# A recommender with gathers, one-hot lookups and two layers: TensorE's stages in another order, words of two tiles together, one field's one-hots on ScalarE

**Trace summary.** How to read it: one execution, slowest core, us unless ns; L and a number is a source line. 1 busy time by engine, 2 the same in 40 slices (tenths; PEclk the granted TensorE clock), 3 DMA queues, 4 the chain that set the end, 5 groups by cost and what they waited for, 6 DMA issues and landing times.

```text
span 482.9 us, 13888 instructions
## 1 busy us (share of the span) xinstructions
PE 422.4 (87%) x5590; PEld 363.7 (75%) x5590; DVE 401.8 (83%) x755; ACT 193.9 (40%) x420; POOL 342.5 (71%) x363
## 2 busy tenths in 40 slices
PE   0305948999999999999999999999999999999997
PEld 0104837888888798888878888887888888788876
DVE  6469889799897979989797998979799897979651
ACT  0742755415253441525344152534415253441533
POOL 5777777777777777777777777777777777777500
PEclk9999998999999999999999999999999999999999
DMA  5964251111111111111111111011011111010000
GB/s 177 368 204 128 62 158 17 16 30 17 31 16 32 15 13 30 14 29 14 30 13 14 30 13 30 13 30 14 13 30 14 29 14 25 13 14 14 13 3 1
DMA packets 26504, 21.04 MB, mean 44 GB/s; under 512 B 12993, under 2 KB 25329, under 8 KB 26353
## 3 DMA queue, kind: packets, MB, share of 16 engines
q1 hardware_dynamic: 14768, 14.60, 9.8%
q0 software_dynamic: 11488, 6.09, 9.5%
q10 hardware_dynamic: 224, 0.03, 0.0%
HBM read 20.66 MB, written 0.02 MB: 43 GB/s over the span
## 4 chain that ended last, share of the span: by engine, by line
PE 74%; DVE 10%; ACT 9%; issue 4%; DMA 2%; SPq 1%; ACTq 0%; DVEq 0%
PE pt L800 19%; PE pf L753 16%; PE pf L754 15%; PE pt L732 10%; PE pt L810 5%; ACT weight L876 4%; PE pw L720 4%; PE pt L792 3%; DVE picked L551 2%; DVE own_rest L512 2%; PE pt L739 1%; PE pw L773 1%; DMA vb_sb<-in_video_b 1%; ACT title_sums L884 1%; ACT own_high L892 1%
## 5 line engine op out<-in xcount | busy, mean ns | idle before, releaser
L388 POOL DMA_INDIRECT rows<-in_table,fslot x359 | 342.3, 953 | 113.2 <-issue 108.2
L753 PE MATMUL pf<-own_high,q_hot 128*128 128x462 f32 x399 | 155.4, 389 | 4.0 <-DVE picked L551 4.0
L754 PE MATMUL pf<-own_rest,q_hot 128*128 128x462 f32 x399 | 148.6, 373 | 0.0
L876 ACT ACTIVATE weight<-pw 128x784 f32<-128x784 f32 x128 | 102.2, 868 | 27.7 <-PE pw L720 26.8
L800 PEld LDWEIGHTS pt<-xt,w_sb 128*128 128x128 f32 x840 | 94.9, 192 | 5.8 <-ACT xt L917 5.8
L800 PE MATMUL pt<-xt,w_sb 128*128 128x128 f32 x840 | 97.8, 277 | 0.9 <-ACT xt L917 0.5
L753 PEld LDWEIGHTS pf<-own_high,q_hot 128*128 128x128 f32 x399 | 75.0, 188 | 16.5 <-DVE picked L551 7.2
L754 PEld LDWEIGHTS pf<-own_rest,q_hot 128*128 128x128 f32 x399 | 75.3, 189 | 7.2
L502 DVE TENSOR_TENSOR lo_hot<-lo,beside 128x2048 bf16<-128x2048 bf16 x64 | 77.6, 1212 | 0.0
L551 DVE SCALAR_TENSOR_TENSOR picked<-cand_of,ocand,pf 128x462 f32<-128x462 f32 x57 | 39.3, 690 | 43.2 <-PE pf L754 43.1
L720 PEld LDWEIGHTS pw<-hi_part,lo_hot 60*128 60x128 bf16 x2048 | 32.3, 94 | 44.7 <-DVE hi_part L505 19.7
(11 more groups left out here) (108 smaller groups left out, 280.7 us busy)
## 6 DMA issues: line engine op xcount, KB each, us to landing
rows<-in_table,fslot POOLq DMA_INDIRECT x359, 2.4
piece<-in_own_table SPq DMA_DIRECT2D x10, 231.0 KB, 4.1
q_row<-q_rows SPq DMA_DIRECT2D x15, 128.0 KB, 3.1
xt<-in_own_table SPq DMA_DIRECT2D x7, 231.0 KB, 3.8
w_sb<-in_w SPq DMA_DIRECT2D x1, 1536.0 KB, 9.7
h<-in_own_table SPq DMA_DIRECT2D x6, 231.0 KB, 4.2
weight<-in_video_t SPq DMA_DIRECT2D x1, 1024.0 KB
scaled<-in_own_table SPq DMA_DIRECT2D x4, 231.0 KB
```

Source lines behind the costliest of these rows:

```text
L388: pool.indirect_dma_start(out=rows[s][:, f, :], out_offset=None, in_=table, in_offset=bass.IndirectOffsetOnAxis(ap=fslot[s][:, f:f + 1], a ...
L753: nc.tensor.matmul(pcand, hot[:, j, :], own_high[k][:, j, :], start=(j == 0), stop=False)
L754: last = nc.tensor.matmul(pcand, hot[:, j, :], own_rest[k][:, j, :], start=False, stop=(j == JS - 1))
L876: nc.scalar.activation(weight[:, :, first_item:first_item + n * GI].rearrange("p h (n i) -> p i h n", i=GI), pw[:, 2 * half:2 * half + 2, ...
```

**Starting point.**

| what | value |
|---|---|
| median of 3 runs | 485.27 us (485.11 to 486.13) |
| profiled execution | 484.76 us, span 482.9 us |
| PE busy | 422.4 us, 87% of the span, 5590 matmuls |
| DVE busy | 401.8 us, 83%, 755 instructions |
| ACT busy | 193.9 us, 40%, 420 instructions |
| POOL busy | 342.5 us, 71%, 363 instructions |
| chain that ended last | PE 74%, DVE 10%, ACT 9%, issue 4%, DMA 2% |

**Reference program.**

```python
idx = Xi[:, :, 0]
fm_first_order = first_tables[f_idx, idx] * Xv                 # 26 x 12500
emb = second_tables[f_idx, idx] * Xv[:, :, None]               # 26 x 12500 x 32
sum_sq = jnp.sum(emb, axis=1) ** 2
sq_sum = jnp.sum(emb * emb, axis=1)
fm_second_order = 0.5 * (sum_sq - sq_sum)
title_emb = jnp.sum(title_table[title_feature] * title_value[:, :, None], axis=1)   # 6250 x 32
video_emb = video_feature @ video_W.T + video_b
deep_emb = jnp.concatenate([emb.reshape(B, F * E), title_emb, video_emb], axis=1)
x = relu(relu(deep_emb @ W1 + b1) @ W2 + b2)
total = fm_first_order.sum(1) + fm_second_order.sum(1) + x.sum(1) + bias[0]
```

**Modification.** TensorE's order in a tile: the fold of title t goes from the end of the iteration before to behind the first products; the first candidate stage has four pieces instead of three; the first layer waits for the two halves of xt one after the other; the second layer goes ahead of candidates 2; title is done in two halves around candidates 3.

VectorE prepares the words of two tiles at once, in every second tile, and no longer makes the one-hots of own field 1. ScalarE makes those: for each of 7 pieces |q - q_of|, and then relu(1 - distance) over all. ScalarE also does the halves of its weight copies in another order among the copies of title and xt. In the prologue the weight copies go ahead of the splitting of pieces, products no longer wait for the title table, and ScalarE runs one small activation early. In the last tile one transpose goes earlier.

```diff
-A_STAGES = [range(0, 3), range(3, JS)]
+A_STAGES = [range(0, 4), range(4, JS)]
+WORDS = 2 * GROUPS
+TITLE_STAGES = [range(0, HI // 2), range(HI // 2, HI)]
...
 # VectorE, prologue
-            words(0, 0, 1)
-            one_hots(0, [0, 1])
-            for n in range(0, 5):
-                subtract_high(n)
+            words(0)
+            spread_words(0)
+            one_hots(0, 0, [0, 1])
             dve.wait_ge(index_loaded, 16)
             other_slots()
             own_rows()
             prepare(1, 1)
-            for n in range(5, 9):
+            one_hots(0, 0, [2])
+            for n in range(0, 2):
                 subtract_high(n)
-            one_hots(0, [2])
-            for n in range(9, EARLY):
+            one_hots(0, 0, [3])
+            for n in range(2, JS):
                 subtract_high(n)
-            one_hots(0, [3])
-            words(1, 1, 1)
-            one_hots(1, [0])
...
             own_one_hots(1, 1, 0)
-            one_hots(1, [1])
-            own_one_hots(1, 1, 1)
+            one_hots(0, 1, [0])
+            for n in range(JS, EARLY):
+                subtract_high(n)
+            one_hots(0, 1, [1])
...
 # VectorE, tile
                 fields(u, s, prepared=True)
-                one_hots(t + 1, [2])
+                one_hots(u + s, 1 - s, [2])
                 look_up(t + 1, 1 - s, 0)
-                if splitting:
-                    for n in range(EARLY, EARLY + JS):
-                        subtract_high(n)
-                else:
+                split(0, LATE_SLOTS)
+                if not splitting:
                     own_one_hots(t + 1, 1 - s, 2)
-                one_hots(t + 1, [3])
-                words(t + 2, s, u + 2)
+                if s == 0:
+                    words(u + 1)
+                one_hots(u + s, 1 - s, [3])
+                split(LATE_SLOTS, 2 * LATE_SLOTS)
+                if s == 0:
+                    spread_words(u + 1)
                 look_up(t + 1, 1 - s, 1)
-                if splitting:
-                    for n in range(EARLY + JS, len(PIECES)):
-                        subtract_high(n)
-                else:
+                if not splitting:
                     own_one_hots(t + 1, 1 - s, 3)
-                one_hots(t + 2, [0])
+                second_bias(t, ph2, h2_summed, t + 1)
+                one_hots(u + 1, s, [0])
+                split(2 * LATE_SLOTS, 2 * JS)
                 if not splitting:
                     look_up(t + 1, 1 - s, 2)
-                second_bias(t, ph2, h2_summed, t + 1)
...
                 own_one_hots(t + 2, s, 0)
-                one_hots(t + 2, [1])
+                one_hots(u + 1, s, [1])
                 if not splitting:
                     look_up(t + 1, 1 - s, 3)
-                own_one_hots(t + 2, s, 1)
...
 # TensorE, tile
                 products(t + 1, 0)
+                fold_title(t)
                 candidates(t + 1, 0, A_STAGES[0])
                 products(t + 1, 1)
...
                 candidates(t + 1, 0, A_STAGES[1])
-                pe.wait_ge(xt_ready, 2 * t + 2)
                 for m in range(KH):
                     for k in range(KB):
+                        if m == 0 and k in (0, FPB):
+                            pe.wait_ge(xt_ready, 2 * t + (1 if k == 0 else 2))
                         last = nc.tensor.matmul(ph1[:, m, :], w1_sb[:, k, m * P:(m + 1) * P], xt[s][:, k, :],
...
                 products(t + 1, 3)
-                if 2 in own:
-                    candidates(t + 1, 2, range(JS))
                 pe.wait_ge(h1_ready, t + 1)
                 for k in range(KH):
                     last = nc.tensor.matmul(ph2, h1[s][:, k, :], w2_sb[:, k, :], start=(k == 0), stop=(k == KH - 1))
                 last.then_inc(h2_summed, 1)
+                if 2 in own:
+                    candidates(t + 1, 2, range(JS))
+                title(t + 1, TITLE_STAGES[0])
                 if 3 in own:
                     candidates(t + 1, 3, range(JS))
-                title(t + 1)
+                title(t + 1, TITLE_STAGES[1])
                 if before_last:
                     share_transposes(0)
                     share_transposes(1)
                     pe.wait_ge(share_xt_ready, 2)
-                else:
-                    fold_title(t + 1)
...
 # TensorE, last tile and prologue
+                share_transposes(2)
                 for n, (a, b) in enumerate(SHARES[1:], 1):
-                    if n + 1 < len(SHARES):
-                        share_transposes(n + 1)
+                    if n == len(SHARES) - 1:
+                        share_transposes(n)
...
-            pe.wait_ge(title_loaded, 32)
             pe.wait_ge(video_ready, B // VCHUNK)
             for c in range(CHUNKS):
                 products(0, c)
-            title(0)
-            fold_title(0)
+            pe.wait_ge(title_loaded, 32)
+            title(0, range(HI))
...
 # ScalarE
+            def own_one_hots(t, s, loads):
+                act.wait_ge(q_loaded[s], 16 * loads)
+                behind = own_of(t - 1)
+                if behind:
+                    act.wait_ge(candidates_summed[behind[-1]], turn(t - 1, behind[-1]))
+                for j in range(JS):
+                    nc.scalar.activation(q_hot[1][:, j, :], q_row[s][:, 1, :], ACT.Abs,
+                                         bias=q_minus[:, j:j + 1]).then_inc(apart_ready, 1)
+                act.wait_ge(apart_ready, JS * turn(t, 1))
+                nc.scalar.activation(q_hot[1][:], q_hot[1][:], ACT.Relu, bias=1.0,
+                                     scale=-1.0).then_inc(q_hot_ready[1], 1)
...
             def tile(u, s):
                 t = 2 * u + s
-                for c in range(AHEAD):
-                    weights(t + 1, c)
+                weights(t + 1, 0, [0])
+                title(t, s)
+                weights(t + 1, 0, [1])
+                weights(t + 1, 1, [0])
                 act.wait_ge(transposed, 2 * t + 1)
                 nc.scalar.activation(xt[s][:, 0:FPB, :], pt[0][:], ACT.Copy).then_inc(xt_ready, 1)
+                weights(t + 1, 1, [1])
                 act.wait_ge(transposed, 2 * t + 2)
...
-                if isinstance(t, int) and t == 0:
-                    for n in range(EARLY, EARLY + JS):
-                        high_part(n)
+                own_one_hots(t + 1, 1 - s, u + 1)
+                high_parts(0, LATE_SLOTS)
                 act.wait_ge(h1_summed, t + 1)
...
                 weights(t + 1, 2)
-                if isinstance(t, int) and t == 0:
-                    for n in range(EARLY + JS, len(PIECES)):
-                        high_part(n)
+                high_parts(LATE_SLOTS, 2 * LATE_SLOTS)
                 weights(t + 1, 3)
+                high_parts(2 * LATE_SLOTS, 2 * JS)
+                second_sum(t)
...
-                    title(t + 1, 1 - s)
-                    second_sum(t)
+                    title_groups(t + 1)
...
 # ScalarE, prologue
+            act.wait_ge(word_constants_loaded, 32)
+            nc.scalar.activation(square_s[0:Q, 0:PARTS - 1], wconst[:], ACT.Copy)
...
-            for c, pieces in enumerate([range(0, 2), range(2, 5), range(5, 9), range(9, EARLY)]):
-                if c == 2:
+            for c, pieces in enumerate([range(0, 2), range(2, 6), range(6, 10), range(10, EARLY)]):
+                weights(0, c)
+                if c == 0:
                     act.wait_ge(q_step, 7)
                     act.dma_start(q_rows[0, :, :], own_q[:]).then_inc(q_written, 16)
                 for n in pieces:
                     high_part(n)
-                weights(0, c)
-            title(0, 0)
+            title_groups(0)
```

More of the change, by code:

```diff
@@ L74 @@
 USES = [SLOT_OF[:n + 1].count(SLOT_OF[n]) for n in range(len(PIECES))]
-A_STAGES = [range(0, 3), range(3, JS)]
+A_STAGES = [range(0, 4), range(4, JS)]
 RING = 2
-AHEAD = 2
+WORDS = 2 * GROUPS
+TITLE_STAGES = [range(0, HI // 2), range(HI // 2, HI)]
 def looked_up_ahead(t):
@@ L132, in build @@
         early_squares = sb("early_squares", [P, 1])
-        tindex = [sb(f"tindex{s}", [Q, GROUPS], i32) for s in range(2)]
-        tvalue = [sb(f"tvalue{s}", [Q, GROUPS]) for s in range(2)]
+        tindex = sb("tindex", [Q, 2, GROUPS], i32)
+        tvalue = sb("tvalue", [Q, 2, GROUPS])
         wconst = sb("wconst", [Q, PARTS - 1])
         count16 = sb("count16", [Q, P], i16)
[L139 to L145, removed]
+        wneg = sb("wneg", [Q, WORDS])
+        wsum = sb("wsum", [Q, WORDS])
+        wrow = sb("wrow", [Q, WORDS], i32)
+        whi = sb("whi", [Q, WORDS], i32)
+        wlo = sb("wlo", [Q, WORDS], i32)
+        wpart = [sb(f"wpart{k}", [Q, WORDS], bf16) for k in range(PARTS - 1)]
+        wrest = [sb(f"wrest{k}", [Q, WORDS]) for k in range(PARTS - 1)]
         counting = sb("counting", [Q, P], bf16)
-        part2 = sb("part2", [Q, GROUPS, 2], bf16)
-        lo2 = sb("lo2", [Q, GROUPS, 2], bf16)
-        key2 = sb("key2", [Q, GROUPS, 2], bf16)
+        part2 = sb("part2", [Q, WORDS, 2], bf16)
```

(151 more changed lines are left out.)

**Outcome.** Change in run time: -3.6%.

The changed kernel takes 468.06 us (median of 4, 467.66 to 468.94), the kernel before beside it 485.39 us: a ratio of 0.9643, 95% interval 0.9626 to 0.966. 17.3 us are gone. The profiled execution has a span of 466.3 us against 482.9 us.

The account below looks back on a forecast made before the run. TensorE was taken to set the pace, with GpSimd's gathers as a cap. About 6.5 us steady gain, 6 from the prologue and 0.5 from the tail sum to 13 us: 472.5 us, range 467 to 480.

Parts of the forecast that it names:

- The small waits go: TensorE's loop: fold after title_sums 5.5 us, candidates for picked 4.0, products for weight copies 3.3; nearly all 12.8 us go.
- A new wait for the second half of xt: First layer: a 0.87 us weight copy ahead of that half, covered by fewer candidates, costs 0.4 us a tile, some 6 us.
- The prologue: Before the loop: about 6 us won, most of tile 0's 7.4 us title wait and some of the start.
- GpSimd caps the gain: Gather stream: 22 gathers make 27.6 us a tile, just under 28.13; a gain much over 15 us would run into it.
- VectorE's relief counts nothing by itself: VectorE loses work (the words, one q_hot) but mostly waits for TensorE, so no gain from that alone.
- ScalarE's one-hots fall into idle time: ScalarE in each tile: the one-hots fit its idle time during the first layer; no size given.
- The tail: End of the kernel: a gain of 0.5 us.
- The way to slower: ScalarE delays xt 1.2 us a tile, later splitting of pieces undoes the early gain: about 488 us; slower had chance 0.06.

**Why the prediction was right, and where its terms were off.**

The prediction was 472.5 us, range 467 to 480; the kernel took 468.06 us, near the low end.

The main cause: the new order of TensorE's stages, with ScalarE's copies in an order to match, took the short waits out of TensorE's loop. With the old order put back alone the kernel took 480.82 us instead of 468.06, so the new order is worth 12.8 of the 17.3 us; with the old prologue put back alone it took 472.52 us, so the new prologue is worth 4.5. In the trace a tile takes 27.45 us instead of 28.15 (9.0 us over the 13 tiles from tile 1 to tile 14), and the loop starts 7.8 us earlier. The loop's gain is cut off by GpSimd's gathers, which now pace the kernel.

That the time fell within the range is in part luck. The prediction took 6 us off for a wait that did not occur, and in its place the gathers, which it expected to stay clear of, held TensorE up for 4.3 us in these 13 tiles. With one gather fewer in each of tiles 2 to 14 the kernel took 464.64 us, below the range.

- **The small waits go (said: nearly all of 12.8 us). Right.** TensorE's idle time over 13 tiles fell from 12.2 to 4.3 us, and those 4.3 us are a new wait, for gathered rows. Waits for the fold, for picked and for weight copies no longer occur in the loop. They come back when the old order is put back, at 28.11 us a tile. Where the gathers did not hold TensorE up, with the old prologue, its 13 tiles took 351.72 us without any idle time, 14.2 us less than the 365.91 before.
- **A new wait for the second half of xt (said: 0.4 us a tile, 6 us in all). Wrong; this is the term that was mis-sized.** It measured 0. TensorE has no wait at the first layer, neither in the changed kernel nor with one gather fewer a tile. ScalarE's copies and then the first layer, from the timeline of one tile of the changed kernel (start us, us, what):

```profile
239.91 0.60 ACT L944 ACTIVATE xt<-pt 128x512 f32<-128x512 f32 x1 [0.33 <-PE pt L806]
240.40 0.86 ACT L888 ACTIVATE weight<-pw 128x784 f32<-128x784 f32 x1
...
241.78 0.36 ACT L949 ACTIVATE xt<-pt 128x256 f32<-128x256 f32 x1
```

```profile
241.30 6.52 PE L815 MATMUL pt<-xt,w_sb 128*128 128x128 f32 x56
```

  The second half of xt is there at 241.78 + 0.36 = 242.14 us. The first layer starts without it at 241.30. Its 28 matmuls stand in the trace as 56 records, 6.52 / 56 = 0.116 us apart, so the four that need only the first half take eight records, 0.93 us, and reach to 242.23. The prediction counted only the candidates ahead of the layer as cover for the weight copy, and left out these four matmuls, which the split wait lets start. By this working the copy is hidden with 0.1 us to spare; with one wait for both halves the layer could not have started before 242.14, 0.84 us later. The split was not tried alone.
- **The prologue (said: 6 us). Right in kind; the size depends on where it is read.** The first layer of tile 1 starts 7.8 us earlier than before. With the old order of stages the new prologue alone starts it 4.1 us earlier and makes the kernel 4.5 us faster. With the new order the old prologue starts it 8.9 us later, but makes the kernel only 4.5 us slower, since the loop is capped.
- **GpSimd caps the gain (said: much over 15 us would run into it). Right, and met earlier than the prediction took it.** It expected to stay below the cap with 13 us; in fact VectorE waits for rows from tile 1 on, 2.05 us a tile, and 0.33 us of it reaches TensorE. That the earlier start used up TensorE's distance to the gathers fits the run with the old prologue, in which VectorE had no such wait in the loop. With one gather fewer a tile, TensorE took 27.04 us a tile and waited for nothing in the loop. The last of the 359 gathers starts at 454.95 us before and at 456.53 us after: the gathers did not get faster, and the kernel, which ended 28 us behind that gather, now ends 10 us behind it.
- **VectorE's relief counts nothing by itself. Right.** With VectorE as relieved as in the changed kernel and the old order of stages, the loop took 28.11 us a tile; with the one-hots given back to VectorE the kernel took 468.55 us. Whether the new order needs the rest of the relief (the words of two tiles together) was not tried.
- **ScalarE's one-hots fall into idle time. Right.** In the tile shown above, the seven |q - q_of| take 2.14 us and the relu 0.95 us; they end at 246.40 us, and ScalarE then still waits 1.46 us for the first layer. There is one load of activation tables in the whole run, 1.28 us at 1.75 us, as in the kernel before. The Trainium skill, "ScalarE: Activation LUTs", Table sets, says that cheap functions such as relu, copy, identity and abs are in every set; the single load agrees.
- **The tail (said: 0.5 us). Wrong: 0.2 us were lost.** From tile 14's first layer to the end it is 32.45 us before and 32.68 after. In the last tile, which goes in parts as its rows arrive, TensorE waits 0.37 us for a copy of the part gathered last.
- **The way to slower** (xt delayed by 1.2 us a tile, the prologue's gain taken back) did not come about. Its own terms, 18 us for xt against 12.8 us of waits and 0.5 us of the tail, make about 490 us and not 488.

GpSimd shows 74% busy while it paces the kernel, below TensorE's 91% and VectorE's 80%, since about 0.30 us of each gather's 1.25 us are issue. The Trainium skill, "Perfetto Trace Analysis", Identifying the Most-Contended Engine, says to go by the occupancy percentage for GpSimd; this trace differs, and the chain (POOL 68%, issue 23%) decides.

**What to carry to other kernels.**

An engine that waits for no other is full, whatever its busy share: its count times its spacing (here 22 gathers of 1.25 us, 27.5 us a tile) is a floor for the loop, to be set beside the pace of the engine that leads before a gain is added up. An earlier start counts only as far as that floor lets it: in the new order, starting the loop 8.9 us earlier brought 4.5 us at the end. Before saying whether two gains add up, put each back alone and compare all four times: here 12.8 and 4.5 us add up to the whole, though in the trace two effects of some 5 us cancel behind that. Short waits of an engine that is 97% busy in its loop are taken out by putting other ready work of that engine between the producer and the consumer, and a wait split in two lets the part of the work that is ready start.

**What was not expected of the hardware.**

The earlier start lost part of itself to TensorE's clock. In the profiled execution of the changed kernel the granted clock is 0.50 of full speed, the level of 1.2 GHz, from 18 to 30 us, 0.72 from 36 to 48 us, in tile 0, and 0.76 from 72 to 78 us, in tile 1; from tile 1's first layer on it is 1.00, the level of 2.4 GHz. Two candidates matmuls of one line are 0.77 us apart in tile 0 (line 766 at 38.73 and 39.50 us) instead of 0.42 (55.08 and 55.50). For the 14 matmuls of those two stages that is about 14 x 0.17 = 2.4 us of longer work. Not all of it is lost, since TensorE waits 1.57 us for VectorE's hi_part behind the first eight.

The kernel with one gather fewer, which does the same work in tile 0, shows what reaches the first layer. From 42 to 48 us (engines as above, then granted clock), the changed kernel, that run, and the kernel before:

```profile
42.00:48.00 6.00, 4.57 (x48) 4.13 (x49) 5.80 (x13) 3.73 (x7) 4.36 (x5) 0.72 0.26 75
```

```profile
42.00:48.00 6.00, 4.12 (x56) 3.55 (x56) 5.80 (x12) 3.33 (x7) 4.48 (x6) 0.95 0.36 99
```

```profile
42.00:48.00 6.00, 5.05 (x100) 4.46 (x100) 5.93 (x13) 0.81 (x2) 4.74 (x5) 1.00 0.18 28
```

From the start of tile 0's transposes to its first layer the changed kernel took 3.68 us (44.02 to 47.70) and that run 2.09 us (44.76 to 46.85): by this estimate some 1.6 us go with the lower clock. The kernel before ran at 1.00 up to 66 us, though TensorE was busy for only 6.4 of its first 36 us, against 12.8 in the changed kernel; behind its wait of 7.4 us in tile 0 it was at 0.58 from 72 to 78 us. The dips do not belong to one kernel: executions of the kernel before have a mean granted clock from 0.961 to 0.993. What sets when they come was not tried.
